# Latent products by token tile, and a new order of the norm before them, on eight cores

**Trace summary.** How to read it: one execution, slowest core, us unless ns; L and a number is a source line. 1 busy time by engine, 2 the same in 40 slices (tenths; PEclk the granted TensorE clock), 3 DMA queues, 4 the chain that set the end, 5 groups by cost and what they waited for, 6 DMA issues and landing times.

```text
span 397.3 us, 6147 instructions; the slowest of 8 cores (390.5 to 397.3 us)
## 1 busy us (share of the span) xinstructions
PE 357.2 (90%) x2283; PEld 314.8 (79%) x2283; DVE 299.8 (75%) x421; ACT 249.9 (63%) x473; POOL 230.0 (58%) x163
## 2 busy tenths in 40 slices
PE   7999798988899998999799999987999849999992
PEld 6968698888898887998589888766888648888840
DVE  4755899999999868668787886768689664758732
ACT  3785879977677346469643699896999755201100
POOL 1498579999998316444546436279599598000000
PEclk9899989999999999999999999998999969999998
DMA  7971950200100646999983896797889963218400
GB/s 203 327 248 45 287 202 0 107 1 2 55 0 2 211 113 206 282 325 326 308 266 164 270 318 258 247 310 289 317 308 271 322 266 119 94 48 287 143 0 26
DMA packets 14845, 75.22 MB, mean 189 GB/s; under 512 B 1616, under 2 KB 2016, under 8 KB 9184
## 3 DMA queue, kind: packets, MB, share of 16 engines
q1 hardware_dynamic: 14672, 74.77, 57.0%
q10 hardware_dynamic: 144, 0.07, 0.1%
HBM read 74.56 MB, written 0.28 MB: 188 GB/s over the span
## 4 chain that ended last, share of the span: by engine, by line
PE 37%; issue 19%; POOL 14%; DVE 10%; ACT 8%; DMA 8%; SPq 1%; POOLq 0%; DVEq 0%; ACTq 0%
PE psum L354 8%; PE psum L356 8%; PE psum L355 8%; POOL ssm_scratch L680 7%; DMA keep_raw<-in_w_in 4%; DMA beside_pair<-in_mlp_pair 4%; PE psum L361 3%; ACT keep_wh L261 3%; POOL beside_pair L1148 2%; PE psum L860 2%; PE psum L1347 2%; POOL ssm_scratch L668 2%; DVE work_probs L1488 2%; PE psum L1338 1%; PE psum L1359 1%
## 5 line engine op out<-in xcount | busy, mean ns | idle before, releaser
L1148 POOL TENSOR_TENSOR beside_pair<-beside_pair 128x512 f32<-128x512 f32 x42 | 69.0, 1667 | 52.2 <-DMA beside_pair<-in_mlp_pair 50.8
L680 POOL TENSOR_TENSOR ssm_scratch<-ssm_scratch,ssm_cm 128x1024 f32<-128x1024 f32 x23 | 54.7, 2387 | 9.3 <-DVE ssm_scratch L800 9.3
L261 ACT ACTIVATE keep_wh<-keep_raw 128x2048 fp32r<-128x2048 f32 (+3 forms) x31 | 57.8, 1871 | 1.5 <-PE psum L356 1.2
L271 DVE TENSOR_TENSOR keep_wl<-keep_raw,keep_wh 128x2048 fp32r<-128x2048 f32 (+3 forms) x21 | 50.6, 2415 | 7.7 <-ACT keep_wh L261 7.6
L307 POOL TENSOR_TENSOR keep_ln_small<-keep_ln_small,keep_minus_half 128x1 f32<-128x1 f32 x13 | 7.6, 586 | 81.4 <-DVE keep_ln_small L303 81.4
L271 POOL TENSOR_TENSOR keep_wl<-keep_raw,keep_wh 128x512 fp32r<-128x512 f32 x32 | 46.4, 1481 | 8.5 <-ACT keep_wh L261 8.4
L354 PE MATMUL psum<-keep_xh,keep_wh 128*128 128x256 f32 x168 | 48.6, 289 | 0.4 <-DVE keep_xl L337 0.3
L355 PE MATMUL psum<-keep_xl,keep_wh 128*128 128x256 f32 x168 | 47.7, 284 | 0.0
L356 PE MATMUL psum<-keep_xh,keep_wl 128*128 128x256 f32 x168 | 47.6, 283 | 0.0
L860 PE MATMUL psum<-keep_const,ssm_scratch 128*128 128x128 f32 x272 | 36.5, 274 | 5.9 <-POOL ssm_scratch L680 5.7
L354 PE MATMUL psum<-over_split_diag_h,over_normed_u_turned_h 128*128 128x256 f32 x112 | 35.4, 316 | 3.1 <-DVE over_normed_u_turned_l L818 2.4
(11 more groups left out here) (212 smaller groups left out, 963.9 us busy)
## 6 DMA issues: line engine op xcount, KB each, us to landing
beside_pair<-in_mlp_pair SPq DMA_DIRECT2D x21, 1024.0 KB, 8.0
keep_raw<-in_mlp_pair SPq DMA_DIRECT2D x10, 1024.0 KB, 5.7
keep_raw<-in_w_q SPq DMA_DIRECT2D x8, 1024.0 KB, 10.1
keep_raw<-in_w_o SPq DMA_DIRECT2D x8, 1024.0 KB, 10.3
keep_raw<-in_w_gu SPq DMA_DIRECT2D x5, 1024.0 KB, 9.3
keep_raw<-in_w_kv SPq DMA_DIRECT2D x5, 1024.0 KB, 8.6
keep_raw<-in_w_in SPq DMA_DIRECT2D x3, 1024.0 KB, 13.5
keep_raw<-in_w_out SPq DMA_DIRECT2D x2, 1024.0 KB, 16.4
```

The source lines that it names most:

```text
L261: nc.scalar.activation(hi_of(name), raw_of(name), ACT.Copy).then_inc(w_hi, 1)
L271: ins = eng.tensor_tensor(lo_of(name)[:, part], raw_of(name)[:, part], f32(hi_of(name)[:, part]), ALU.subtract)
L680: nc.gpsimd.tensor_tensor(slot[h][s % 2], slot[h][s % 2], weights(4 * h, 4), ALU.mult).then_inc(weighted_pool, 1)
L1148: ins = nc.gpsimd.tensor_tensor(dw[i % 2][:, part], dw[i % 2][:, part], dm[i % 2][:, part], ALU.subtract)
```

**Timings so far.**

| what | us |
|---|---|
| time, median of 3 runs | 400.31 |
| lowest, highest | 400.07, 400.9 |
| the profiled execution's own time | 399.29 |
| its span, slowest core (3) | 397.3 |
| its spans, all cores | 390.5 to 397.3 |
| PE busy | 357.2 (90%) |
| DVE busy | 299.8 (75%) |
| ACT busy | 249.9 (63%) |
| POOL busy | 230.0 (58%) |

**Computes.**

```python
x = x + _layernorm(_L0_ffn_ref(_layernorm(x)))      # first MLP: y, its norm, added to x
h = _layernorm(x)                                   # what attention sees
q = h @ Wq.T ; k_r0 = h @ Wkr.T
c_kv = h @ Wdk.T                                    # the latents, 512 channels
k_c = c_kv @ Wupk.T ; v = c_kv @ Wupv.T
...
# the second MLP's weights: base + mean(|w - base|) * sign(w - base), the "differences"
```

**Change tried.** The latent products are made by token tile: the first tile's high part is multiplied before the second tile is turned, in place of 24 warm-up products, and 8 warm-up products follow; the first tile's low part and all of the second tile come after the second tile's transposes. In the norm, VectorE scales the second tile's result before it normalises the first tile, splits the first tile's low part before it normalises the second, and no longer subtracts rstd*mean from x; that is done where a core's own rows are picked, in group 6 of attention. GpSimd does one difference in two pieces between the powers of the norm, and not after it. ScalarE does that difference between the two tiles' high parts, and splits the plain key weights one place earlier.

```diff
--- before.py
+++ after.py
@@ -354,6 +354,24 @@
         nc.tensor.matmul(out, th, mh, start=first, stop=False)
         nc.tensor.matmul(out, th, ml, start=False, stop=False)
         return nc.tensor.matmul(out, tl, mh, start=False, stop=last)
+
+    of_tile = lambda ap, t: as_seq(ap)[:, :, t, :]
+
+    def tile_high(parts, t):
+
+        for dst, hi, lo, opens, _ in parts:
+            for k in range(KM):
+                moving = f32r_tile(xh, k, t)
+                nc.tensor.matmul(of_tile(dst, t), hi[:, k, :], moving, start=opens and t == 0 and k == 0, stop=False)
+                nc.tensor.matmul(of_tile(dst, t), lo[:, k, :], moving, start=False, stop=False)
+
+    def tile_low(parts, t):
+        for dst, hi, lo, _, closes in parts:
+            for k in range(KM):
+                mm = nc.tensor.matmul(of_tile(dst, t), hi[:, k, :], f32r_tile(xl, k, t), start=False, stop=closes and t == TT - 1 and k == KM - 1)
+        return mm
+
+    f32r_tile = lambda x, k, t: of_tile(x[:, k, :], t)
 
     def keep_warm(pe, n, b):
 
@@ -1002,20 +1020,31 @@
             dve.wait_ge(ln_normed, normed_before(x_unit(stage_end, t)) + 1)
             add_mean(dve, y_unit(stage_end, t), n_done + t, x[:, t, :])
 
-    def finish_dve(dve, stage_end, n_done, y_banks, x_banks, scaled_of=None):
-        for t in range(TT):
-            u_y, u_x = y_unit(stage_end, t), x_unit(stage_end, t)
-            dve.wait_ge(y_prod, n_done + t + 1)
-            y = bank(y_banks[t]) if scaled_of is None else scaled_of(dve, t)
-            ln_moments_of(dve, u_y, y)
-            add_scaled(dve, u_y, n_done + t, x[:, t, :], y)
-            ln_moments_of(dve, u_x, x[:, t, :])
-            ln_normalise(dve, u_x, xn[:, t, :], x[:, t, :])
-        for t in range(TT):
-            tokens_low(dve, n_done + TT + t, t, x_banks[t])
-        for t in range(TT):
-            dve.wait_ge(ln_normed, normed_before(x_unit(stage_end, t)) + 1)
-            add_mean(dve, y_unit(stage_end, t), n_done + t, x[:, t, :])
+    def finish_mlp0_dve(dve):
+        y_of, x_of = (lambda t: y_unit(END_MLP0, t)), (lambda t: x_unit(END_MLP0, t))
+        dve.wait_ge(y_prod, TT + 1)
+        y = scaled_down(dve, 0)
+        ln_moments_of(dve, y_of(0), y)
+        add_scaled(dve, y_of(0), TT, x[:, 0, :], y)
+        ln_moments_of(dve, x_of(0), x[:, 0, :])
+        dve.wait_ge(y_prod, TT + 2)
+        y = scaled_down(dve, 1)
+        ln_normalise(dve, x_of(0), xn[:, 0, :], x[:, 0, :])
+        ln_moments_of(dve, y_of(1), y)
+        add_scaled(dve, y_of(1), TT + 1, x[:, 1, :], y)
+        ln_moments_of(dve, x_of(1), x[:, 1, :])
+        tokens_low(dve, 2 * TT, 0, X_BANKS[0])
+        ln_normalise(dve, x_of(1), xn[:, 1, :], x[:, 1, :])
+        tokens_low(dve, 2 * TT + 1, 1, X_BANKS[1])
+
+    def finish_mlp0_pool(pool):
+        first = DIFFS_MLP0 - 2
+        ln_rstd_of(pool, y_unit(END_MLP0, 0))
+        ln_rstd_of(pool, x_unit(END_MLP0, 0))
+        diff_piece(pool, first, 0)
+        ln_rstd_of(pool, y_unit(END_MLP0, 1))
+        diff_piece(pool, first, 1).then_inc(d_sub, 1)
+        ln_rstd_of(pool, x_unit(END_MLP0, 1))
 
     def finish_pool(pool, stage_end, diff=0):
         for u in range(stage_end, stage_end + 2 * TT):
@@ -1141,11 +1170,15 @@
         at_least(sp, d_sign, i - 1)
         sp.dma_start(pair[i % 2][:, :, :], D["mlp_pair"][:, :, i * DC:(i + 1) * DC]).then_inc(d_in[i % 2], 16)
 
+    def diff_piece(pool, i, n):
+        if n == 0:
+            pool.wait_ge(d_in[i % 2], 16 * (i // 2 + 1))
+        part = slice(n * DM, (n + 1) * DM)
+        return nc.gpsimd.tensor_tensor(dw[i % 2][:, part], dw[i % 2][:, part], dm[i % 2][:, part], ALU.subtract)
+
     def diff_sub(pool, i):
-        pool.wait_ge(d_in[i % 2], 16 * (i // 2 + 1))
-        for first in range(0, DC, DM):
-            part = slice(first, first + DM)
-            ins = nc.gpsimd.tensor_tensor(dw[i % 2][:, part], dw[i % 2][:, part], dm[i % 2][:, part], ALU.subtract)
+        for n in range(DC // DM):
+            ins = diff_piece(pool, i, n)
         ins.then_inc(d_sub, 1)
 
     def diff_act(act, i):
@@ -1187,14 +1220,27 @@
     used_at |= {"latent": (c_prod, KM), "rope_k": (kr_prod, TT), "plain_k": (kp_prod, TT), "value0": (v_prod, TT), "value1": (v_prod, 2 * TT)}
     KR_BANKS, KP_BANKS, V_BANKS = (4, 7), (0, 1), ((2, 3), (5, 6))
 
+    def latents(fs):
+        hi, lo = (w("latent").rearrange("p (f k o) -> p f k o", f=KM, k=KM) for w in (hi_of, lo_of))
+        return [(bank(f)[:, 0:SEQ], hi[:, f, :, :], lo[:, f, :, :], True, True) for f in fs]
+
+    def first_latents(pe):
+        pe.wait_ge(t_hi, 2 * TT + 1)
+        weight_ready(pe, "latent")
+        tile_high(latents(range(KM)), 0)
+
     def kv_pe(pe, first_queries):
+        pe.wait_ge(t_lo, 2 * TT + 1)
+        tile_low(latents(range(KM)), 0)
+        pe.wait_ge(t_hi, 3 * TT)
+        for f in range(2):
+            tile_high(latents([f]), 1)
         pe.wait_ge(t_lo, 3 * TT)
-        weight_ready(pe, "latent")
-        hi, lo = (w("latent").rearrange("p (f k o) -> p f k o", f=KM, k=KM) for w in (hi_of, lo_of))
-        for f in range(KM):
-            for k in range(KM):
-                mm = split_product(bank(f)[:, 0:SEQ], (xh[:, k, :], xl[:, k, :]), (hi[:, f, k, :], lo[:, f, k, :]), k == 0, k == KM - 1)
-            mm.then_inc(c_prod, 1)
+        for f in range(2):
+            tile_low(latents([f]), 1).then_inc(c_prod, 1)
+        for f in range(2, KM):
+            tile_high(latents([f]), 1)
+            tile_low(latents([f]), 1).then_inc(c_prod, 1)
 
         def by_token(name, dst, tall, t, done):
             weight_ready(pe, name)
@@ -1231,7 +1277,6 @@
             act.wait_ge(v_prod, i * TT + t + 1)
             nc.scalar.activation(values[:, t, i * BANK:(i + 1) * BANK], bank(V_BANKS[i][t]), ACT.Copy).then_inc(v_kept, 1)
 
-        split_high(act, "plain_k")
         for f in range(KM):
             act.wait_ge(c_prod, f + 1)
             nc.scalar.activation(ch[:, f, :], bank(f)[:, 0:SEQ], ACT.Copy).then_inc(c_hi, 1)
@@ -1290,7 +1335,17 @@
 
     def own_rows(dve):
 
-        nc.vector.tensor_scalar(own_x[:, :], x[:, 0, :], sel[0], None, ALU.mult).then_inc(picked, 1)
+        for t in range(TT):
+            u = y_unit(END_MLP0, t)
+            nc.vector.tensor_tensor(ln_small[:, u, 10:11], ln_small[:, u, 6:7], ln_small[:, u, 9:10], ALU.mult).then_inc(shift_made, 1)
+        shift_of = lambda t: ln_small[:, y_unit(END_MLP0, t), 10:11]
+        part, own_shift = (ln_small[:, y_unit(END_MLP0, 0), 11 + i:12 + i] for i in range(2))
+        dve.wait_ge(shift_made, 2 * TT)
+        nc.vector.tensor_scalar(part, shift_of(0), sel[0], None, ALU.mult).then_inc(shift_picked, 1)
+        dve.wait_ge(shift_picked, 1)
+        nc.vector.scalar_tensor_tensor(own_shift, shift_of(1), sel[1], part, ALU.mult, ALU.add).then_inc(shift_picked, 1)
+        dve.wait_ge(shift_picked, 2)
+        nc.vector.tensor_scalar(own_x[:, :], x[:, 0, :], sel[0], own_shift, ALU.mult, ALU.subtract).then_inc(picked, 1)
         dve.wait_ge(picked, 3)
         nc.vector.scalar_tensor_tensor(own_x[:, :], x[:, 1, :], sel[1], own_x[:, :], ALU.mult, ALU.add).then_inc(owned, 1)
 
@@ -1308,7 +1363,7 @@
         sem("scored"), sem("neg_max"), sem("p_exped"), sem("p_inverse"), sem("p_normed"))
     p_turned, p_kept, o_sum, o_hi, o_lo, o_prod, att_done, mask_made = (
         sem("p_turned"), sem("p_kept"), sem("o_sum"), sem("o_hi"), sem("o_lo"), sem("o_products"), sem("attention_done"), sem("mask_made"))
-    ends_zero = sem("probs_ends_zero")
+    ends_zero, shift_picked = sem("probs_ends_zero"), sem("shift_picked")
     used_at |= {f"q{g}": (q_prod, g + 1) for g in range(GROUPS)} | {f"o{g}": (o_prod, g + 1) for g in range(GROUPS)}
     COEFF_GROUP, OWN_ROWS_GROUP = GROUPS - 1, 6
     Q_BANK, QT_BANK, S_BANKS, PT_BANKS, OT_BANK, ACC_BANK = 2, 3, (0, 1), (4, 5), 6, 7
@@ -1612,7 +1667,7 @@
         ln_moments_of(dve, Y_MLP1, bank(OUT_BANK))
         ln_normalise(dve, Y_MLP1, xn[:, 0, :], bank(OUT_BANK))
         dve.wait_ge(ln_normed, normed_before(Y_MLP1) + 1)
-        dve.wait_ge(x_shifted, 2 * TT + 1)
+        dve.wait_ge(x_shifted, TT + 1)
         nc.vector.tensor_tensor(own_x[:, :], own_x[:, :], xn[:, 0, :], ALU.add).then_inc(x_added, 1)
 
 
@@ -1675,9 +1730,9 @@
             mlp0_pe(pe)
             keep_warm(pe, 9, 0)
             turn_tokens(pe, x_unit(END_MLP0, 0), 2 * TT, 0, X_BANKS[0])
-            keep_warm(pe, 24, 0)
+            first_latents(pe)
+            keep_warm(pe, 8, MLP0_BANKS[0])
             turn_tokens(pe, x_unit(END_MLP0, 1), 2 * TT + 1, 1, X_BANKS[1])
-            keep_warm(pe, 5, 0)
             att_pe(pe)
             mlp1_pe(pe)
 
@@ -1712,9 +1767,10 @@
             scan_act(act)
             out_proj_act(act)
             mlp0_act(act)
-            for t in range(TT):
-                tokens_high(act, 2 * TT + t, t, X_BANKS[t])
+            tokens_high(act, 2 * TT, 0, X_BANKS[0])
             diff_act(act, DIFFS_MLP0 - 2)
```

(6 more changed lines are left out.)

**Estimate beforehand.** TensorE was taken to bound the kernel, so the end of the latents should move its end. Latents +0.2 us and VectorE's delay by GpSimd +0.8 us gave 401.3 us, range 397.2 to 402.8; faster 0.37, same 0.15, slower 0.48.

**After the run.** New time over old: 1.0071, so slower.

The changed kernel takes 402.74 us (median of 22 runs) where the kernel before takes 400.21 us (22 runs beside them). The ratio is 1.0071, with a 95% interval of 1.0052 to 1.0089: slower by 0.7%, about 2.8 us. The forecast was 401.3 us, a quarter of a per cent. The ratio leaves out the runs that are more than 1.5% above the fastest of their kernel, four of the 22 of the changed one.

The account below looks back on a forecast made before the run.

Parts of the forecast that it names:

- Half a product costs about the same as a whole one: TensorE's latents: a 128-column product taken at 0.115 us, 64 cost 7.4 us; latents end at 220.7 instead of 220.5 us.
- The strongest way to the other side: TensorE's latents: half a product costs about half, 0.07 us; latents done 2 to 4 us earlier, 397.3 us; faster given 0.37.
- The 8 warm-up products take 0.9 us: TensorE before the second transposes: 0.9 us of warm-up after 3.7 us of products, transposes again done near 213.3 us.
- the end of the second transposes: TensorE in the norm: first copy at 208.1, then 3.7, 0.9 and 0.45 us; written as near 213.3 us.
- Each GpSimd piece is ahead of VectorE: In the norm: first normalisation and second scaled addition each lose about 1 us, less up to 1.2 us slack; loss 0.8 us.
- TensorE's new waits cost nothing: TensorE in the norm: the sum has no term for waits or clock, only up to 1.2 us of TensorE slack.

**Why the prediction had the direction right and the size wrong.**

The forecast was +1.0 us, 401.3 us; measured was +0.71%, about 2.8 us, 402.74 us. The main cause of the measured outcome is that the change disturbs TensorE in two ways while the norm runs. GpSimd's pieces of a weight difference, moved into the norm, hold up VectorE's first normalisation (0.55 us, now about 1.4 in six of eight cores) and its scaled addition (0.75 us, now 1.75). And TensorE, which used to be filled with warm-up products, waits 0.69 us for the first tile's copy, after up to 0.6 us before that tile's transposes; behind such waits its granted clock fell to half in 2 of 8 cores, 3.3 us each, in its profile.

With the difference behind the norm and four warm-up products in the wait, the kernel took 1.0005 of the time of before, split latents and all. With the warm-up products alone it took 1.0052, with the difference alone 1.0081 (four runs). With TensorE's old order and the difference still in the norm it took 1.0044, with both put back 1.0002. So either disturbance by itself costs 0.4 to 0.8%, and neither has to be joined by the other.

How much of the 2.8 us the fall of the clock is, the timed runs tell roughly. Of the 144 cores in the 18 runs that the ratio rests on, 20 had a mean clock under 0.97, and their spans are 400.6 us in the mean against 396.5 us for the others. The 12 runs with such a core have a median of 402.9 us, the 6 runs without one 401.7 us. By this estimate about 1.5 us of the loss are there without a fall and 1.2 us come with it. With the wait bridged 1 of 80 cores had such a clock, with the difference put back none of 32, with both 1 of 96.

Step by step:

- *Half a product costs about the same as a whole one, 0.115 us, so the split wins nothing.* Right: 64 of them and four transposes took 7.53 us in every core, 0.11 us each. The Trainium skill's page "TensorE: Matmul & The Clock Gate", section "LDWEIGHTS (loading the stationary operand)", has a load last, in ns, its columns divided by 1.2, by which an estimate for 128 columns is 107 ns. The trace's 0.11 us from one new weight tile to the next agrees with it; its row of a single load says 0.19 us, and these rows overlap. The strongest way to the other side, half the price for half a product and a kernel of 397.3 us, did not come.
- *The 8 warm-up products take 0.9 us, so the second transposes stay where they were.* Wrong by half: they took 1.8 us. A float32 product is two instructions in the trace; the row of 24 of them said x48. That is 0.9 us more than was counted; the latent products, at 0.11 us and not 0.115 us each, gave about half of it back, and the split costs 0.6 us in the stretch and not 0.2 us. (The prediction's own terms put the end of the second transposes at 213.15 us, where it wrote near 213.3 us; the slip is small.) The warm-up products are not waste, though: without them the kernel took 1.023 of the time of before.
- *Each GpSimd piece is ahead of VectorE, and costs it about 1 us twice, 0.8 us at the end.* The mechanism was right where the piece did start first, and the term is too small. The first normalisation took 1.38 to 1.53 us in six of eight cores, where it had taken 0.55 us, and the scaled addition 1.75 us in all eight, where it had taken 0.75 us. In one core the piece's data came late, it started 0.15 us behind the normalisation, and there it was GpSimd that paid, 1.53 us for the piece in place of 1.27. The second normalisation, which the prediction did not name, took 1.48 to 1.59 us in four cores. The addition's loss was hidden in the split kernel, since TensorE came to the second transposes later than the norm. The term as a whole was given 0.8 us; its measure in the stretch is 0 to 0.9 us, 0.37 us in the mean (16.65 us with the waits bridged, 16.28 us with the contention gone too). In the time of the slowest core it is more: 1.0052 against 1.0005 with the wait bridged, about 1.9 us, and 1.0044 against 1.0002 with whole latents, about 1.7 us. That is twice the 0.8 us. "GPSIMD Engine Reference" of the Trainium skill, section "Specifications", says that GpSimd and VectorE share their SBUF interfaces, with contention for VectorE's two-port modes or two SBUF inputs; the scaled addition, with two SBUF tensors, agrees, and it agrees too that in core 7 the scaling of the second tile, which reads one operand from PSUM, kept its 0.69 us beside a piece.
- *TensorE's new waits cost nothing, and nothing was said of the clock.* This is the step that failed. The forecast counted only TensorE's slack, not that the removed warm-up products had stood in the place of a wait. With the difference put back, bridging the wait took the kernel from 1.0081 to 1.0005 of the time of before, about 3 us; and the fall of the clock in the profile, 3.3 us in a core, is larger than every term of the sum, while the time is that of the slowest core.

What stays open: the difference put back alone left 1.0081, from four runs whose profile shows neither contention nor a fall of the clock in the stretch. That bridging the wait brings this to 1.0005 says that the wait matters; where those runs lost the time was not seen, and their mean clocks do not point to a fall. That the waits are what lets the clock fall is argued from where it fell, and from its absence in all eight cores of the traces in which one of the two waits or both are gone; core by core it is not shown. Nor does the mean of 0.37 us in the stretch by itself give the 0.4 to 0.5% that contention costs the slowest core.

**What to carry to other kernels.**

Where useful work replaces warm-up products, look at what the engine will wait for between its pieces: behind waits of 0.9 us in all, which had been filled before, two cores lost 3.3 us each, and on eight cores the slowest counts. Work that another engine does beside a latency chain should not start right behind the result that the chain waits for: with its data there, it started ahead of the chain's next operation in every core of the trace. Look also at what its start hangs on, since a late transfer turned the race round in one core. Two such causes need not add: the removal of either one gave nothing clear of the noise, and only the kernel without both showed what they cost.

**What the runs showed of the hardware.**

A latent product of 128 columns costs nearly as much as one of 256: 0.112 us against 0.122 us in a stream, with a new weight tile for each. The granted clock fell behind short waits, and not in every core with the same waits: after 0.24 and 0.69 us in core 2 of the changed kernel, not after 0.61 and 0.69 us in its core 5; after 0.20 and 0.69 us in core 1, not after the same two waits in core 6. Without the 8 warm-up products the cores that waited 1.57 us more before the second transposes fell, at 22 to 23.5 us for the stretch, and the ones that waited up to 0.64 us did not. It fell ahead of the norm too: behind a wait of 2.70 us in the first MLP in core 7 of the changed kernel, and behind 3.50 us in core 0 of the kernel with whole latents and the difference behind the norm, while core 3 of the kernel before kept it behind 2.74 us.

A GpSimd piece that started ahead of VectorE's operation kept its 1.26 to 1.28 us, and VectorE's took 0.8 to 1.0 us longer. Where the normalisation started first it kept its 0.55 us and the piece took 1.53 us.
